# One block for both stages of an S4D, attention and FFN kernel, with wider angle jobs and h transfers from two engines

### What is the reference?

```python
# tokens: S4D kernel, H = 128 rows, N = 64 states, L = 1024, for 16 batches
dtA = A * dt[:, None]                      # A = -exp(inv_A_real) + 1j * A_imag
Cc = Bc * Cc * (exp(dtA) - 1.0) / A
V = exp(dtA[:, :, None] * arange(1024))
h = 2.0 * einsum('chn,hnl->chl', Cc, V).real          # (16, 128, 1024)
# attention: 32 query heads, 8 KV heads of 128, rotary, causal softmax
h = h + attention(layernorm(h), wq, wk, wv, wo)
# FFN: one 1024 x 1024 product and 16 experts of rank 16
y = layernorm(h)
h = h + y @ W.T + bias + sum_e coeffs_e * scales_e * (y @ A_e.T) @ B_e.T
```

### What was edited?

Both stages are emitted into one block, so that each engine goes from the first stage's work to the second's with no end of a block between. A pad of 3584 columns (`gap`) keeps `wh` and `wl` clear of what the first stage still uses. The angle and exponent jobs issue four 32-row tiles over two bank pairs at a time, where it was two tiles and one pair. Four magnitude buffers stand where three did, and `result` and the chunk copies start four chunks behind. ScalarE makes four weight high parts once `lt` is ready, ahead of exponent job 4, and VectorE makes three low parts behind its last row product. The first stage also issues the Sqrt table load and 20 warm-up matmuls at its end. Half of the h transfers are issued by GpSimd, and SyncE waits for all of them ahead of its bias and weight transfers. The reciprocal and the first `qsc` product are moved forward on VectorE, and `minus` is made later on ScalarE.

```diff
-TURN_AT = 5
-RESULT_FROM, COPY_FROM = 2, 3
-WARM = 16
+TURN_AT = 4
+NMAG = 4
+RESULT_FROM, COPY_FROM = 4, 4
+EARLY_HIGH, EARLY_LOW = 4, 3
+WARM = (12, 10, 20)
+GAP = 3584
...
@@ sync, first stage
             for k in range(NCHK):
                 sp.wait_ge(h_read, k + 1)
-                for gl in range(CG):
-                    s = k * CS + gl * S4
-                    sp.dma_start(kept.h[s:s + S4].rearrange("s c l -> s (c l)"),
-                                 hx[:, k, gl * NP:(gl + 1) * NP]).then_inc(kept.h_in, 16)
+                for gl in range(CG // 2):
+                    sp.dma_start(h_rows(k, gl), hx[:, k, gl * NP:(gl + 1) * NP]).then_inc(kept.h_in, 16)
@@ vector, first stage
+            dve.wait_ge(job_read, Q_JOB + 2)
+            v.tensor_tensor(qsc[:, 0], qsc[:, 0], qmag[:], ALU.mult).then_inc(qsc_ready, 1)
...
             dve.wait_ge(job_read, Q_JOB + 4)
-            for i in range(2):
-                last = v.tensor_tensor(qsc[:, i], qsc[:, i], qmag[:], ALU.mult)
-            last.then_inc(qsc_ready, 1)
+            v.tensor_tensor(qsc[:, 1], qsc[:, 1], qmag[:], ALU.mult).then_inc(qsc_ready, 1)
...
+            for i in range(EARLY_LOW):
+                dve.wait_ge(kept.w_hi, i + 1)
+                v.tensor_tensor(kept.wl[:, i, :], raw[:, i, :], kept.wh[:, i, :].bitcast(F32),
+                                ALU.subtract).then_inc(kept.w_lo, 1)
@@ gpsimd, first stage
+            for k in range(NCHK):
+                pool.wait_ge(h_read, k + 1)
+                for gl in range(CG // 2, CG):
+                    pool.dma_start(h_rows(k, gl), hx[:, k, gl * NP:(gl + 1) * NP]).then_inc(kept.h_in_pool, 16)
@@ scalar, first stage
-                if k >= 3:
-                    act.wait_ge(row_ready, k - 2)
-                a(mag[:, k % 3], pair_ps[n % NPAIR][:].rearrange("q z x -> q (z x)"), ACT.Exp).then_inc(job_read, 1)
+                if k >= NMAG:
+                    act.wait_ge(row_ready, k - NMAG + 1)
+                a(mag[:, k % NMAG], pair_ps[n % NPAIR][:].rearrange("q z x -> q (z x)"), ACT.Exp).then_inc(job_read, 1)
+                if k == NMAG - 1:
+                    act.wait_ge(lt_ready, LEFTS)
+                    for i in range(EARLY_HIGH):
+                        act.wait_ge(kept.raw_in[i], 16)
+                        a(kept.wh[:, i, :], raw[:, i, :], ACT.Copy).then_inc(kept.w_hi, 1)
                 if k >= COPY_FROM:
                     chunk_copy(k - COPY_FROM)
+            act.wait_ge(kept.in_const, 48)
+            a(kept.scratch[:], kept.ident[:, 0:1], ACT.Sqrt)
@@ tensor, first stage
-            def free_pair(n):
-                if n >= NPAIR:
-                    pe.wait_ge(job_read, n - NPAIR + 1)
+            def free_pairs(n):
+                if n + 2 > NPAIR:
+                    pe.wait_ge(job_read, n + 2 - NPAIR)
+
+            def bank(n, j):
+                return pair_ps[(n + j // 2) % NPAIR][:, j % 2, :]
+
+            def turn_jobs(n, passes):
+                free_pairs(n)
+                for j in range(4):
+                    mm(bank(n, j), magic[tile(j)], plus[tile(j), cols_p], start=True, stop=False)
+                passes(plus, False)
+                for j in range(4):
+                    mm(bank(n, j), magic[tile(j)], minus[tile(j), cols_p], start=False, stop=False)
+                passes(minus, True)
...
             pe.wait_ge(in_head, 16)
-            warm(WARM)
+            warm(WARM[0], head[:, 0:P], turn_ps[:, 0:P])
+            pe.wait_ge(steps_ready, 1)
+            pe.wait_ge(rates_ready, 1)
+            q_rates()
+            warm(WARM[1], head[:, 0:P], turn_ps[:, 0:P])
+            pe.wait_ge(turns_ready, 1)
             pe.wait_ge(steps_ready, 3)
...
+            q_turns(0, cols_s)
+            q_turns(2, cols_c)
+            for k in range(0, NCHK, 2):
                 row_turns(k)
-                if k == TURN_AT - 1:
+                if k == TURN_AT:
                     pe.wait_ge(in_ident, 16)
                     turn_weights()
-            for k in range(NCHK):
+            for k in range(0, NCHK, 2):
                 row_rates(k)
                 if k >= RESULT_FROM:
-                    result(k - RESULT_FROM)
-            for k in range(NCHK - RESULT_FROM, NCHK):
+                    result((k - RESULT_FROM) // 2)
+            for k in range((NCHK - RESULT_FROM) // 2, NCHK):
                 result(k)
+            warm(WARM[2], kept.ident[:], pair_ps[0][:, 0, 0:P])
@@ second stage
+            sp.wait_ge(h_in, 16 * NCHK * CG // 2)
+            sp.wait_ge(kept.h_in_pool, 16 * NCHK * CG // 2)
             sp.dma_start(bias[:], ins["bias"]).then_inc(bias_in, 16)
...
-            for i in range(4):
-                weights(i)
-            load_sqrt()
             deviation(0)
...
             dve.wait_ge(kept.in_const, 48)
-            for i in range(3):
-                weights(i)
-            dve.wait_ge(h_in, 16 * NCHK * CG)
+            dve.wait_ge(h_in, 16 * NCHK * CG // 2)
+            dve.wait_ge(kept.h_in_pool, 16 * NCHK * CG // 2)
             statistics(0)
@@ program
-        s4d(nc, ins, kept)
-        transformer(nc, ins, kept, out_dram)
+        with ExitStack() as early:
+            front = s4d(nc, ins, kept, ctx, early)
+        rest = transformer(nc, ins, kept, ctx, out_dram)
+        block = ctx.enter_context(nc.Block())
+        front(block)
+        rest(block)
```

More of the change, by code:

```diff
@@ L106, in __init__, with s4d @@
         self.mask, self.ident = sb("mask", [P, SEQ]), sb("ident", [P, P])
+        self.scratch = sb("scratch", [P, 1])
         self.raw_in = [sem(f"raw_in{i}") for i in range(NRAW)]
-        self.in_const, self.h_in = sem("in_const"), sem("h_in")
-def s4d(nc, ins, kept):
+        self.in_const, self.h_in, self.h_in_pool = sem("in_const"), sem("h_in"), sem("h_in_pool")
+        self.w_hi, self.w_lo = sem("w_hi"), sem("w_lo")
+        self.wh = self.wl = None
+def s4d(nc, ins, kept, ctx, early):
@@ L113, in s4d @@
     raw, lora_w = kept.raw, kept.lora_w
[L114 to L169, removed]
@@ new lines, in sb, with sem @@
+    def sb(name, shape, dt=F32):
+        return early.enter_context(nc.sbuf_tensor(name, shape, dt))
+    def sem(name):
+        return ctx.enter_context(nc.semaphore(name))
+    N = NSTATE
+    lt = sb("lt", [P, 2, SEQ, CA])
+    mag, waves = sb("mag", [P, NMAG, CE]), sb("waves", [P, NCHK, CE])
+    hx = sb("hx", [P, NCHK, CG * NP])
+    plus, minus = sb("plus", [P, STEP_COLS], F32R), sb("minus", [P, STEP_COLS], F32R)
+    magic = sb("magic", [P, P], F32R)
+    turns, rates = sb("turns", [P, NQ, 2, N], F32R), sb("rates", [P, NQ, 2, N], F32R)
@@ new lines, in s4d @@
+    head = sb("head", [P, HEAD_COLS])
+    decays, freqs, bre_bim = sb("decays", [P, NQ + 1, N]), sb("freqs", [P, NQ + 1, N]), sb("bre_bim", [P, 2, N])
+    steps = sb("steps", [P, STEP_COLS + P])
+    coef = sb("coef", [P, 2, BPC, N])
+    dt = sb("dt", [P, NQ + 1])
+    e1, e1i = sb("e1", [P, 4, NQ + 1]), sb("e1i", [P, NQ + 1], I32)
+    are, ar = sb("are", [P, NQ + 1, N]), sb("ar", [P, NQ + 1, N])
+    theta, kk = sb("theta", [P, NQ + 1, N]), sb("kk", [P, NQ + 1, N])
+    turn2, turn_hi = sb("turn2", [P, NQ, 2, N]), sb("turn_hi", [P, NQ, 2, N], F32R)
@@ new lines, in s4d @@
+    ar_hi = sb("ar_hi", [P, NQ, N], F32R)
+    t = sb("t", [P, 10, N])
+    u = sb("u", [P, 5, N])
+    f = sb("f", [P, 4, BPC, N])
+    w4 = sb("w4", [P, 4, BPC, N])
+    below = sb("below", [P, N], I32)
+    weights = sb("weights", [P, 2, BPC, 2 * N])
+    pq = sb("pq", [P, 2, BPC, SEQ])
+    qsc, qmag = sb("qsc", [P, 2, SEQ, NA]), sb("qmag", [P, SEQ, NA])
+    pair_ps = [early.enter_context(nc.psum_tensor(f"pair{i}", [P, 2, BANK], F32)) for i in range(NPAIR)]
+    res_ps = [early.enter_context(nc.psum_tensor(f"res{i}", [P, BANK], F32)) for i in range(2)]
@@ new lines, in s4d @@
+    turn_ps = res_ps[1]
+    in_head, in_decays, in_freqs, in_b, in_steps, in_ident, in_coef, in_lw = (
+        sem(f"in_{x}") for x in ("head", "decays", "freqs", "b", "steps", "ident", "coef", "lw"))
+    dve_done, pool_done = sem("dve_done"), sem("pool_done")
+    steps_ready, turns_ready = sem("steps_ready"), sem("turns_ready")
+    are_ready, rates_ready = sem("are_ready"), sem("rates_ready")
+    lw_ready = sem("lw_ready")
+    job_ready, job_read = sem("job_ready"), sem("job_read")
+    decay_ready, abs_ready, small_sin = sem("decay_ready"), sem("abs_ready"), sem("small_sin")
@@ L171, in s4d, with emit @@
+    square_ready, inverse_ready, f_ready = sem("square_ready"), sem("inverse_ready"), sem("f_ready")
+    weights_ready, w_turned, w_copied = sem("weights_ready"), sem("w_turned"), sem("w_copied")
+    qsc_ready, lt_ready = sem("qsc_ready"), sem("lt_ready")
+    row_ready = sem("row_ready")
+    chunk_done, h_read = sem("chunk_done"), sem("h_read")
+    def emit(block):
         log_dt, zcol, half_pi = head[:, 0:NQ + 1], head[:, NQ + 1:NQ + 2], head[:, NQ + 2:NQ + 3]
@@ L178, in s4d, with h_rows @@
```

(185 more changed lines are left out.)

5 lines of the change are left out of this document (removed).

### What did one profiled run look like?

How to read it: one execution, slowest core, us unless ns; L and a number is a source line. 1 busy time by engine, 2 the same in 40 slices (tenths; PEclk the granted TensorE clock), 3 DMA queues, 4 the chain that set the end, 5 groups by cost and what they waited for, 6 DMA issues and landing times.

```text
span 381.7 us, 6608 instructions; the slowest of 8 cores (377.0 to 381.7 us)
## 1 busy us (share of the span) xinstructions
PE 342.0 (90%) x2604; PEld 303.1 (79%) x2604; DVE 250.5 (66%) x384; ACT 211.3 (55%) x395; POOL 66.7 (17%) x82
## 2 busy tenths in 40 slices
PE   6793680399998999999999999999999999979996
PEld 6781560288998989989989988988998998757984
DVE  5867640855577874883883883783784786897623
ACT  3677252524557863873772872872872775752520
POOL 0600000000022301301310410410320321064000
PEclk9656586579999999999999999999999999999999
DMA  7900033517163454454444345356356252643302
GB/s 162 297 11 0 10 58 67 204 60 259 67 193 138 146 183 147 141 176 157 155 158 178 124 155 218 112 166 222 110 167 220 102 174 73 194 176 112 110 2 110
DMA packets 19951, 52.61 MB, mean 138 GB/s; under 512 B 6096, under 2 KB 7504, under 8 KB 19920
## 3 DMA queue, kind: packets, MB, share of 16 engines
q1 hardware_dynamic: 19920, 52.18, 42.4%
HBM read 50.08 MB, written 1.05 MB: 134 GB/s over the span
## 4 chain that ended last, share of the span: by engine, by line
PE 77%; DVE 4%; ACT 1%; issue 0%; POOL 0%; DVEq 0%
PE acc L689 12%; PE acc L691 12%; PE acc L690 12%; PE proj L690 11%; PE proj L689 11%; PE proj L691 11%; PE score L784 4%; PE turn L793 2%; DVE wl L1009 2%; PE turn L689 1%; PE turn L690 1%; PE turn L691 1%; DVE xn L1043 1%; ACT wh L870 1%; DVE xl L1009 0%
## 5 line engine op out<-in xcount | busy, mean ns | idle before, releaser
L1009 DVE TENSOR_TENSOR wl<-raw,wh 128x1024 fp32r<-128x1024 f32 x90 | 111.0, 1248 | 32.9 <-ACT wh L870 31.4
L870 ACT ACTIVATE wh<-raw 128x1024 fp32r<-128x1024 f32 x92 | 95.5, 1056 | 41.6 <-PE acc L691 30.9
L689 PE MATMUL proj<-xh,wh 128*128 128x256 f32 x336 | 97.3, 290 | 0.0
L690 PE MATMUL proj<-xl,wh 128*128 128x256 f32 x336 | 95.0, 283 | 0.0
L691 PE MATMUL proj<-xh,wl 128*128 128x256 f32 x336 | 95.0, 283 | 0.0
L690 PEld LDWEIGHTS proj<-xl,wh 128*128 128x128 f32 x336 | 64.4, 192 | 0.4
L689 PEld LDWEIGHTS proj<-xh,wh 128*128 128x128 f32 x336 | 64.3, 192 | 0.4
L691 PEld LDWEIGHTS proj<-xh,wl 128*128 128x128 f32 x336 | 64.3, 191 | 0.0
L652 POOL TENSOR_TENSOR rot<-rot,sin 128x256 f32<-128x256 f32 x40 | 32.4, 811 | 135.0 <-ACT rot L908 134.9
L914 ACT ACTIVATE prob<-prob,stat 128x128 f32<-128x128 f32 x64 | 25.0, 391 | 54.9 <-DVE stat L1080 54.9
L689 PE MATMUL acc<-wh,oh 128*128 128x512 f32 x128 | 51.0, 398 | 0.0
(11 more groups left out here) (169 smaller groups left out, 485.7 us busy)
## 6 DMA issues: line engine op xcount, KB each, us to landing
raw<-in_stream SPq DMA_DIRECT2D x92, 512.0 KB, 4.1
h<-hx SPq DMA_DIRECT2D x32, 32.0 KB
out<-h SPq DMA_DIRECT2D x3, 256.0 KB, 2.0
bias<-in_bias SPq DMA_DIRECT2D x1, 512.0 KB, 3.5
steps<-in_steps SPq DMA_DIRECT2D x1, 448.0 KB, 5.4
out<-h SPq DMA_DIRECT2D x2, 128.0 KB, 2.0
decays<-in_decays SPq DMA_DIRECT2D x1, 160.0 KB, 4.1
freqs<-in_freqs SPq DMA_DIRECT2D x1, 160.0 KB, 3.9
```

Source lines behind the costliest of these rows:

```text
L689: mm(out, wah, bh, start=start, stop=False)
L690: mm(out, wah, bl, start=False, stop=False)
L870: nc.scalar.activation(dst, src, ACT.Copy).then_inc(done, 1)
L1009: v.tensor_tensor(dst, src, hi.bitcast(F32), ALU.subtract).then_inc(done, 1)
```

### How fast was the old version?

| | before |
|---|---|
| time, median of 3 runs | 383.79 us (383.37 to 384.08) |
| profiled execution: its own time | 383.52 us |
| its span, slowest core (of 8: 377.0 to 381.7) | 381.7 us |
| TensorE busy | 342.0 us (90%) |
| VectorE busy | 250.5 us (66%) |
| ScalarE busy | 211.3 us (55%) |
| GpSimd busy | 66.7 us (17%) |
| granted clock of the eight cores, mean | 0.927 to 0.946 |

### What happened to the run time?

The edit saved 1.0% of the run time.

The changed kernel takes 379.53 us (median of 12 runs, 377.91 to 382.33) where the kernel before took 383.39 us beside it (12 runs, 381.88 to 387.55): a ratio of 0.9899, 95% interval 0.9865 to 0.9934, so 3.9 us or 1.0% faster. The forecast was 371.0 us with a range of 366.0 to 376.5: right direction, but less than a third of the gain forecast. Runs in which the cores of one die were slowed at a lower clock are left out of every ratio.

What follows compares the result with a forecast made beforehand. TensorE was taken as full from about 84 us, so only the first weight matmul's start and clock could move. Join 8.3 us, front 0.5 and clock 3.9 sum to 12.7 us gained: 371.0 us, range 366.0 to 376.5.

Steps and rivals of the forecast that it cites:

- TensorE is full from about 84 us: Weight matmul stretch: this work stays unchanged; only the first weight matmul's start, 74.82 us, and its clock can move.
- two for each chunk, 1.2 us, and they keep up with the chunks: Join: SyncE's 16 remaining h issues, 0.6 us each, keep pace with chunk copies; statistics 9.8 us earlier.
- 1.5 us for GpSimd: Join: allowance for GpSimd's h issues, which no row prices, taken off the 9.8 us to leave 8.3 us.
- the 59.6 forecast: Join: statistics start near 59.6 us, last issue 1.2 us and landing 2 us behind the last copy at 56.40.
- The join: Between stages: h transfers are the chain, block end and splits stand behind them; 8.3 us gained after GpSimd's allowance.
- The front end: First stage: paired angle jobs bring lt 1.5 us earlier, early splits delay exponent job 4 about that; 0.5 us counted.
- The clock term: Start of weight matmuls: warm-up matmuls and a shorter gap keep most speed, half of 7.8 us (72.3 to 80.1), 3.9 us.

### Why the prediction had the direction and not the size

**The main cause of the measured gain** is one that the forecast did not hold: the new places of the second stage's tensors in SBUF. The prediction said that TensorE is full from about 84 us and that the change leaves that work alone. The instructions are the same, but 1200 matmuls of that stretch took 178.73 us before and 176.23 us after, on every core. With the placement changed alone the kernel took 380.7 us against 383.4, a ratio of 0.9924 (0.9904 to 0.9943). That is 2.7 us, with an interval of 2.2 to 3.7, where the whole change gave 3.9. Which tensor's place matters, and by what mechanism, wasn't tried and stays open. The Trainium skill, page "SBUF — State Buffer", section "SBUF: two separate sides", says that TensorE's accesses to SBUF never wait on another engine. Nothing in this case shows a collision either, but a full TensorE was 1.4% slower under one placement than under another.

**The step that failed: "two for each chunk, 1.2 us, and they keep up with the chunks".** Halving SyncE's 32 issues of h was to bring the layernorm statistics to 59.6 us, 9.8 us earlier, less 1.5 us for GpSimd. They start at 66.2 us on the profiled core, 66.3 in the median of the cores, against 67.7 before. The term kept 0.6 us an issue as a property of SyncE. With GpSimd's transfers beside them SyncE's issues reached 2.99 us, and 16 of them held SyncE for 17.49 us, as long as the 32 before (17.56); the last ended 6.1 us behind the last copy and not 1.2. The price of a second issuer was thus not GpSimd's own issue time, a steady 0.69 us, but what its transfers did to SyncE's. Three runs show it. With all 32 issued by SyncE the kernel took 377.2 us, statistics at 64.8. With GpSimd's half left out, so that h is incomplete, it took 372.7 us, statistics at 59.9, and SyncE's last issue ended 1.15 us behind the last copy: alone, SyncE does keep up. (That 59.9 is near the 59.6 forecast is in part luck: the last copy came at 55.7 us in the median, 0.7 earlier than assumed, and the statistics 4.0 to 4.3 us behind it, where the forecast had 3.2.) With that half issued by ScalarE it took 378.2 us, SyncE's issues back at 0.55 us, but ScalarE held for 1.46 us a chunk. GpSimd's half costs 379.5 - 372.7 = 6.8 us where 1.5 were allowed; without it the first weight matmul comes 6.9 us earlier in the median of the cores. The Trainium skill, page "DMA: Bandwidth & Descriptors", section "Queues, rings and completion order", says that each DMA engine takes turns between its queues a packet at a time; the records agree in so far as SyncE's packets went from 21 to 60 ns of engine time while the two queues together moved 52 GB/s, not more than the 56 of before. That the larger packets of GpSimd's path (111 of its 650 between 46 and 62 us hold 4096 bytes and take 314 ns each; SyncE's hold 256) are what they wait behind fits this and is not shown.

**The join is otherwise as read.** The h transfers did set the start of the second stage, and splits had stood behind them: before, the last 256-byte packet of h started at 65.8 us on the profiled core and the statistics at 69.5; after, at 65.7 and 66.2. Either half of the change frees this. In two blocks again, with the splits ahead of the join, the statistics came at 66.6 us in the median against 66.3, and the kernel took 379.1 us. In one block, with the splits back behind the join, where they run while h is awaited, the statistics came at 64.0 us, 0.3 to 0.6 behind the start of the last packet, and the kernel took 378.0 us. So the single block makes moving the splits unnecessary, and moving them was not free.

**The front end was counted as 0.5 us gained; no gain shows.** The VectorE product that makes `lt` was to start 1.5 us earlier. It starts at 28.7 us against 30.9 on the profiled cores, but cores differ by more than that with the same instructions. Before, it starts at 27.5 to 28.2 us on four cores and at 30.2 to 30.9 on the other four. On the first four the clock was back at full between 23 and 25 us, on the others between 28 and 30: the first stretch below is core 0's, the second core 1's.

```profile
23.30:28.60 5.30, 4.40 (x44) 2.74 (x38) 3.02 (x2) 5.13 (x7) 0.00 (x0) 1.00 0.00 0
```

```profile
23.30:28.60 5.30, 5.30 (x38) 3.81 (x40) 3.21 (x2) 3.70 (x4) 0.00 (x0) 0.50 0.00 0
```

In the median it starts at 29.2 us before and 28.5 after, but at 27.8 with the placement changed alone, which leaves the first stage's instructions as they were. The same holds for the first h transfer: 43.4, 42.5 and 42.0 us. And the last chunk is copied 3.3 us later, 57.9 us against 54.6. Part is the four early splits, 3.90 us of ScalarE ahead of the fifth exponential: without them the last chunk came at 56.0 us. The rest stands beside pauses of TensorE in the h product, 2.79 us the longest, that also stay when GpSimd's half is left out; their cause wasn't isolated.

**The clock term, 3.9 us, was worth nothing.** Warm-up matmuls and a shorter gap were to keep most of the speed at the start of the second stage. The gap behind the warm-up matmuls is 7.2 us on the profiled core (61.90 to 69.06), and the weight matmuls begin at a clock of 0.50, 1.2 GHz. The first 400 matmuls behind the first weight matmul take 64.8 to 66.1 us on the cores before, 64.9 to 66.2 after, and 64.8 to 66.3 with the placement changed alone, where TensorE idled for 16 us and more ahead of them. The term was also too large: on the core that it was read from, the clock stayed at 0.50 for 5.6 us behind the first weight matmul (74.8 to 80.4 us), of which half is 2.8. With GpSimd's half left out, where the gap was 2.70 us, the 400 matmuls took 64.9 to 65.8 us, but on six of eight cores the clock fell to 0.50 again for 3.4 us between 329 and 336 us, as it did on one core before (343 us) and one after (338 us). In the profiled execution after, two cores (6 and 7) were also granted 0.81 from 342 us on, and took 308.5 and 308.2 us from the first weight matmul to the end, where the other six took 304.0 to 304.7. The first stretch below is core 7's, the second core 0's:

```profile
342.00:380.00 38.00, 34.51 (x159) 29.60 (x158) 15.26 (x18) 9.28 (x11) 2.39 (x1) 0.81 0.17 58
```

```profile
342.00:375.00 33.00, 29.18 (x149) 24.25 (x147) 14.87 (x17) 8.57 (x10) 1.51 (x1) 1.00 0.19 64
```

**The account.** From the first weight matmul to the end the cores take 306.8 us in the median before, 304.6 after and 304.7 with the placement changed alone: so all that was gained behind the join, 2.1 to 2.2 us, is the placement's. Ahead of it, the latest core's first weight matmul comes 2.6 us earlier (74.9 to 72.3 us). The median comes 1.4 us earlier, but that does not measure the join: with the placement changed alone it is at 71.6 us, earlier still, since five of the eight cores were then in the early group. Together this is near 4.7 us. The measured gain is 3.9; executions such as the profiled one give some back at the end, which is not measured by itself.

### What carries over to other kernels?

Half the issues on an engine take half the time only if the other half does not share what serves them: compare the issue times of one queue alone and beside the other before counting on it, and try the plain queue alone. Where work is moved ahead of a join, ask whether the engine was idle behind it anyway; here the moved splits delayed the stage that they left. Before a shift of a median is read as a gain, look whether the cores fall into groups, and compare the latest core too. And a change that moves tensors touches every stretch that reads them, even one whose instructions are the same: compare a fixed count of matmuls in the full stretch before crediting the rest.

### What did the runs show of the hardware that was not expected?

- SyncE's issue of a 32 KB transfer of 256-byte pieces takes 0.55 us alone or beside ScalarE's (medians 0.548), and 0.73 us in the median and 2.99 at most beside GpSimd's on the profiled core (3.57 at most on the eight).
- Matmuls of 512 columns at the full clock came every 232.5 ns with one placement of the tensors and every 227.1 ns with another. The 1200 matmuls took 176.23 us, to 0.01 us, on all cores of every kernel with the new placement, in one block or two; the gain is in the matmuls that read `wh` or `wl`.
- Two h transfers issued by ScalarE hold it for 1.46 us.
- The clock was at 0.50 at the first weight matmul, or within 0.6 us of it, whether TensorE had idled for 16 us ahead of the layernorm's matmuls or for 2.7, and the first 400 matmuls took 64.8 to 66.3 us in the one case and 64.9 to 65.8 in the other.
- The clock was at 0.81 on two cores of one die for the last 38 us of one execution, between the two levels seen elsewhere; no experiment's profiled execution shows it.
